# Layer 0 of a graph network: VectorE's placing and counting of a block's edges move from behind the first and second build of a chunk to behind the third and fourth

## The edit

The placing (`settle_places`) moves from behind build 0 of a chunk to behind build 2, the counting (`tally`) from behind build 1 to behind build 3, and the side work, which has four turns in all, from behind build 3 to behind build 0. For which chunk each works stays the same, and so does every wait.

```diff
                 def between(i, h):
-                    if h == 0:
+                    if h == 2:
                         settle_places(i + RANK_LEAD - 1)
-                    if h == 1:
+                    if h == 3:
                         tally(i + RANK_LEAD)
-                    if h == 3 and i in side:
+                    if h == 0 and i in side:
                         side[i]()
```

## What the kernel has to compute

```python
row, col = src, dst                      # dst is sorted, src is not
xs, xv = split(x[col])                   # 64 scalars, 32 vectors of 3
es, ev = split(edge_attr_32)             # 8 scalars, 8 vectors of 3
s1 = einsum('ea,eb,abc->ec', xs, es, W1);   s2 = einsum('eai,ebi,abc->ec', xv, ev, W2)
v1 = einsum('ea,ebi,abc->eci', xs, ev, W3); v2 = einsum('eai,eb,abc->eci', xv, es, W4)
tp = concat([s1 + s2, v1 + v2])          # scaled, 160 wide
agg = segment_sum(tp @ Wm + bm, row, 6250)
x = layernorm(x + x + concat([x, agg]) @ Wu + bu)
```

## Baseline

| | |
|---|---|
| median of 3 runs | 2653.67 us |
| profiled execution: time, span | 2651.88 us, 2650.1 us |
| TensorE busy | 2427.3 us, 92% |
| VectorE busy | 1881.5 us, 71% |
| ScalarE busy | 1110.3 us, 42% |
| GpSimd busy | 1570.7 us, 59% |
| DMA | 558.64 MB, mean 211 GB/s |

### Profiler output for the unedited kernel

The page is one execution under the profiler, slowest core; times in us unless marked ns, Lnnn a source line. Parts: engine busy times, 40 slices in busy tenths (PEclk is TensorE's granted clock), DMA queues, the critical chain, the costliest instruction groups (busy, mean ns, idle before and its releaser), DMA issues. The chain is left out here.

```text
span 2650.1 us, 51481 instructions
## 1 busy us (share of the span) xinstructions
PE 2427.3 (92%) x15408; PEld 2137.3 (81%) x15408; DVE 1881.5 (71%) x5408; ACT 1110.3 (42%) x2570; POOL 1570.7 (59%) x1677
## 2 busy tenths in 40 slices
PE   6999999999999999985999997999999989999997
PEld 3777777777777777775999996888898889888886
DVE  7677667667766777774677875776777777777776
ACT  4566666666666666652122222222222223222222
POOL 3666566666666666665000003777777777777774
PEclk8999999999999999998999997999999999999998
DMA  7999999999898889883788885333333333333332
GB/s 254 315 318 301 326 320 312 328 317 313 290 301 288 283 291 300 294 283 113 271 288 288 282 286 159 86 88 84 88 99 88 85 99 88 87 85 102 85 88 64
DMA packets 416998, 558.64 MB, mean 211 GB/s; under 512 B 73393, under 2 KB 354848, under 8 KB 404133
## 3 DMA queue, kind: packets, MB, share of 16 engines
q10 hardware_dynamic: 217680, 262.22, 29.8%
q0 software_dynamic: 78640, 139.64, 18.5%
q1 hardware_dynamic: 120406, 153.35, 18.0%
HBM read 326.92 MB, written 228.11 MB: 209 GB/s over the span
## 5 line engine op out<-in xcount | busy, mean ns | idle before, releaser
L448 POOL DMA_INDIRECT placed<-message,slots_now x784 | 764.1, 975 | 451.4 <-ACT message L643 270.4
L1532 POOL DMA_INDIRECT f_y<-y_table,b_rec x782 | 760.2, 972 | 252.9 <-issue 179.2
L543 PEld LDWEIGHTS g_bank<-quad_ring,front_work 128*128 128x128 f32 x4704 | 660.4, 190 | 166.7 <-issue 164.2
L543 PE MATMUL g_bank<-quad_ring,front_work 128*128 x4704 | 734.3, 306 | 58.8 <-issue 52.4
L845 DVE SCALAR_TENSOR_TENSOR front_work<-g_bank,quarter_node,front_work 128x512 f32<-128x512 f32 x588 | 404.4, 743 | 118.5 <-issue 61.0
L1726 PE MATMUL e_bank<-f_msg,f_hot 128*126 128x160 f32 x1564 | 351.1, 306 | 32.7 <-DVE f_msg L1611 31.9
L632 ACT COPY front_work<-front_work 32x512 f32<-32x512 f32 x588 | 362.4, 616 | 12.3 <-issue 1.3
L1731 PE MATMUL e_bank<-f_msg,f_hot 128*126 128x160 f32 x1564 | 323.1, 309 | 40.5 <-DVE f_msg L1611 39.9
L1715 PE MATMUL e_bank<-fc,b_hidden 100*128 100x192 f32 x1564 | 322.3, 328 | 0.0
L1608 DVE TENSOR_TENSOR f_msg<-e_bank,f_y 128x256 f32<-128x256 f32 x391 | 164.8, 422 | 217.5 <-issue 183.7
L1812 ACT COPY block_sums<-e_bank 126x320 f32<-126x320 f32 x196 | 83.4, 426 | 556.9 <-PE e_bank L1726 555.4
(11 more groups left out here) (252 smaller groups left out, 3096.1 us busy)
## 6 DMA issues: line engine op xcount, KB each, us to landing
products<-g ACTq DMA_DIRECT2D x49, 2560.0 KB, 9.6
quad_ring<-products ACTq DMA_DIRECT2D x98, 1280.0 KB
big<-placed SPq DMA_DIRECT2D x49, 1458.0 KB, 7.1
b_lengths<-length_parts SPq DMA_DIRECT2D x294, 60.0 KB
placed<-zeros SPq DMA_DIRECT2D x24, 648.0 KB
front_work<-in_e_t SPq DMA_DIRECT2D x196, 64.0 KB
placed<-message,slots_now POOLq DMA_INDIRECT x784, 7.6
f_y<-y_table,b_rec POOLq DMA_INDIRECT x782, 2.6
```

The costliest lines, as they stand in the source:

```text
L448: pool.indirect_dma_start(v.placed[:, :], bass.IndirectOffsetOnAxis(slots_now[tile // SET % SLOT_SETS][:, tile % SET:tile % SET + 1], 0), ...
L543: pe.matmul(bank_now[:, n * D:n * D + D], spread[batch % SPREADS][:, j, q * P:q * P + P], ring[:, bass.ds(slot + j, 1), :].rearrange("p a ...
L1532: pool.indirect_dma_start(f_y[:, at, :], None, v.y_table[:, :], bass.IndirectOffsetOnAxis(b_rec[d % LOAD_RING][:, b % LOADED, 2 * c + n, 0 ...
```

## On the chip

Run time stayed within half a per cent, up by 0.31%.

The changed kernel takes 2661.74 us (median of 29 runs, 2656.94 to 2671.09), the kernel before in the same comparison 2654.38 us (29 runs). The ratio is 1.0031, 95% interval 1.0022 to 1.0039: slower by 0.3%, where 2642 us was forecast. The profiled execution took 2660.79 us, its span is 2659.0 us.

What follows compares the result with a forecast made beforehand. The prediction took TensorE to bound the kernel where the change acts. The only gain counted was the hitch, 0.24 x 46 = 11 us, with the gap of 1.08 us staying: 2642 us, range 2600 to 2660.

Steps and rivals of the forecast that it cites:

- TensorE bounds the stage: In the stage of layer 0's edges TensorE is busy 190 to 191 of every 200 us, VectorE 143, GpSimd 128.
- VectorE's wait for the rank product: Before the placing VectorE waits 196.4 us for TensorE, 4.4 us a chunk; the change removes this, which is worth nothing.
- a hitch (an idle time) of 0.24 us: TensorE idle inside a chunk's fourth pair, its queue waiting for a build; should go with builds further ahead, 11 us.
- The gap of 1.08 us: TensorE idle on the second pair of each chunk, not tied to VectorE; likeliest it stays.
- VectorE's stall of 1.8 us: VectorE stalls 1.83 us just before TensorE's gap of 1.08 us; if both are one collision, the gap goes too.
- The fast rival of 2603 us: VectorE's stall and TensorE's gap of 1.08 us are one collision and both go: about 2603 us; no separate chance given.
- the worst case: VectorE, paced by pair ends, fetches registers as TensorE does; second 1.08 us gap a chunk, 2704 us; slower by over 0.2%: 0.15.
- VectorE's idle time is off the path: In layer 0's edge stage, removing VectorE's waits is in itself worth nothing; only the builds' lead may be worth something.

## Review

### Why the prediction was wrong

A chunk is 16 tiles of 128 edges and takes TensorE 24.2 us in this stage. The main cause: the change lets small input loads start up to 7 us earlier in each chunk, into the 13.6 us in which a load of 1280 KB for `quad_ring` (the products that TensorE multiplies) has to land, and TensorE, which sets the pace of this stage, then waits for that load: it landed 12.8 us after its issue before and 13.6 us after, in the median, and TensorE's waits for it rose from 3.8 us in 3 places to 11.3 us in 17. With VectorE's new order kept and only those small loads held back to their old times, the kernel took 2650.19 us, 0.9983 of the kernel before (interval 0.9973 to 0.9993); the change as made is at 1.0031 (1.0022 to 1.0039). So the early loads cost 0.48%, about 12.7 us, and the new order without them gives 0.17%, about 4.5 us; each share is known to about 0.1%. The result, 2661.74 us, lies 1.7 us above the range of 2600 to 2660 us and 20 us above the forecast of 2642 us.

- *TensorE bounds the stage, VectorE's wait for the rank product is off the path.* Right. That wait, 196.4 us in all, is gone, and the shortest chunk is as long as it was: 24.13 us after, 24.14 us before.
- *The builds run further ahead of TensorE, so a hitch (an idle time) of 0.24 us in the fourth of a chunk's 8 pairs of tiles goes, 11 us in all.* This is the whole of the forecast gain. Wrong: this term of the sum is nought. The same hitch stands in the trace after, `[0.24 <-issue]` at 626.64 us. It was read as the mark of TensorE's queue waiting for a build that ended only 1.3 us ahead; in the same chunk of the trace after, that build ends 7.8 us ahead (615.63 against 623.46 us) and the hitch has not moved. Over 31 chunks in the middle of the stage the kernel before took 24.14 to 24.28 us each, so nothing that comes and goes held it up there.
- *The gap of 1.08 us on the second pair of each chunk is likely to stay.* Right: 46 times before, 46 times after. Whether VectorE's stall of 1.8 us just before it has a part in it was not settled: in the trace after a stall of 1.82 us is still there (it ends at 618.64 us, TensorE's gap at 620.50), 0.9 us earlier in the chunk, while the gap stands where it was. What it is stays open. The fast rival of 2603 us, for hitch and gap both gone, holds the gap alone (1.08 x 46 = 50 us); with the hitch it would have been 2593 us.
- *In the worst case TensorE gets a second gap of 1.08 us a chunk because VectorE fetches its registers at the same moments, 2704 us.* The way to the slower side was the wrong one. No such gap appeared: 46 gaps before, 46 after.
- *"VectorE's idle time is off the path, so that in itself is worth nothing": here the prediction failed, by a step that was not taken.* VectorE's builds were treated as having one consumer, TensorE, and what else their being earlier does was put at nothing without a reason. They also free the buffers of ids and edge features, and SyncE's whole sequence of loads, node features included, waits on them. That cost 12.7 us. So an engine off the path, by getting ahead, moved transfers ahead. The stretch of 400 to 600 us already showed a DMA share of 0.96 at 318 GB/s in the kernel before, and the kernel before had waits for the ring in its early chunks (3 in all, up to 1.7 us): the ring's load had 0.8 us to spare in the median.
- *Which loads.* The node features, 80 KB a chunk, are most of it: with them alone put back the changed kernel took 2655.01 us, 0.9997 (0.9988 to 1.0006) of the kernel before, 0.34% of the 0.48%. With them alone moved from 15.7 to 9.0 us behind the rank product in the kernel before, and VectorE untouched, it took 2661.05 us, 1.0019 (1.0007 to 1.0031), and the ring's load landed 0.4 us later. And with 128 KB more beside the ring's load in the changed kernel, 2678.3 us, 1.0081 (1.0066 to 1.0097): TensorE's waits for the ring rose from 11.3 to 27.0 us.
- *How the loads collide.* The small loads are issued by SyncE, the ring's by ScalarE, and still they delay it. The Trainium skill, "DMA: Bandwidth & Descriptors", section "Issuing engines are not separate DMA queues", says that transfers started by the scalar, sync or gpsimd engine run on the same 16 DMA engines and interleave; the runs here agree, with the ring's load landing 0.8 us later and 17 waits of TensorE for it against 3 before.
- Left open: why 80 KB of node features, in rows of 512 bytes, cost 0.34% and the 195 KB of ids and edge features that moved as well, mostly in rows of 2 KB, only 0.14%. The number of rows or the moment may count; no run separates them.
- *Where the 0.17% of the new order come from* is not shown by a run of its own, but single traces point to two places. In the last two chunks TensorE, which then has fewer products to make, waits for VectorE's builds with the old order, 3.1 us in 3 places before and 3.2 us with only the node features early; in the four traces with the new order it does not. So the lead that the change gives the builds was worth something, but there and not at the hitch. And in the first 420 us TensorE's waits for the ring fell from 6.0 us to 2.0 us with the new order and the loads held back.

### What to carry to other kernels

Before an engine that has time to spare is made faster or freed of a wait, list everything that its progress releases: buffers it frees let loads start, and where the DMA engines are nearly full (0.91 to 0.96 busy here) those loads can push back the one transfer that has a deadline. Measure the slack of that transfer (issue to first use, and whether any chunk already waits for it), and hold back the loads that have time to spare to a moment when it is not in flight. Here one more build in a wait turned a change that cost 0.3% into one that gave 0.17%.

### What was not expected of the hardware

- The pace of a chunk repeats to 0.14 us over 31 chunks (24.14 to 24.28 us) while the DMA engines are busy 0.91 to 0.96 of the time, and 80 KB moved by 7 us, of some 7 MB a chunk (300 GB/s over 24.2 us), are enough to break it in 10 of 31 chunks.
- Which of two instructions starts first, by some 0.01 us, decides whether a GpSimd scatter takes 0.97 or 1.8 us. Two chunks of the changed kernel, with VectorE's comparison of 128x784 elements (L795) beside a scatter:

```profile
307.87 0.96 DVE L795 TENSOR_TENSOR r_hot<-bucket,count_row 128x784 f32<-128x784 f32 x1
307.95 1.72 POOL L448 DMA_INDIRECT placed<-message,slots_now  x1 [0.31 <-issue]
...
774.17 0.97 POOL L448 DMA_INDIRECT placed<-message,slots_now  x1 [0.30 <-issue]
774.18 0.99 DVE L795 TENSOR_TENSOR r_hot<-bucket,count_row 128x784 f32<-128x784 f32 x1
```

  In the changed kernel 27 scatters started within 0.8 us behind the start of this comparison, and all 27 ended 1.80 to 1.81 us behind it, or in 3 cases 2.14 to 2.15 us; the comparison itself takes 0.96 us. The 30 scatters already under way when it started took 0.97 us. The other traces show the same two groups, with single exceptions. With the comparison at +8.3 us, mostly in a gap of GpSimd, only 5 scatters of the kernel before fell into the first group; at +14.1 us one does in about every second chunk. The Trainium skill, "GPSIMD Engine Reference", section "Specifications", says that GpSimd's SBUF interfaces are shared with VectorE and that VectorE's instructions with two SBUF inputs contend for them; this comparison has two, and the traces fit that. It cost nothing here: the fastest kernel of this study has 29 such chunks with a scatter over 1.25 us, more than the changed kernel's 23.
